# Gathering LoRA A's rows once in memory, loading down's weights one tile at a time, and reordering SyncE's loads and GpSimd's sums in a conditioned MLP

## The edit

Four things are changed. LoRA A's rows of down (eight batches, 16 rows of 2752) are copied once, early in the second half of the first stage, from the table into a scratch tensor `ad_scratch` in the order of use; each later load of them then takes eight DMAs of 32 rows x 4 pairs x 32 elements instead of 32 DMAs of 16 rows x 2 x 32. Each load of down's weights fills the buffer with one tile of all 32 groups by four DMAs, instead of half the groups of two tiles by eight, and the transposes of VectorE follow that layout. SyncE's loads in the down stage are written out in another order: moving operands stand further ahead, and LoRA A's and the weights' loads come between them. GpSimd takes the low part of A22 ahead of the moves T1, T3 and T2, and makes T4 only after S4's and the next unit's A11's low parts.

```diff
+    ad_d = nc.dram_tensor("ad_scratch", [4, 2 * R, F], F32, kind="Internal").ap()
         def first_group(t, q):
+            if t == FULL:
+                return FULL * NQ + q % 2
             return t // 2 * 8 + (q * 2 + t % 2 if t < FULL - 1 else q)
+        def batch_place(w):
+            return 2 * (1 - w % 2) + w // 2
...
             if item[0] == "Ag":
                 return 16
-            if item[0] == "D":
-                return 8 if item[1] < LAST else 4
             return 8 if item[0] == "G" and half_tile(item[1]) else 4
...
-                dst = turned_w[:, j, :, 2 * e:2 * e + 2, :].rearrange("p c q x -> p c (q x)")
-                V.transpose(dst.rearrange("p c (g i) -> p c g i", i=Q),
-                            src[:, :].rearrange("p (g c i) -> p c g i", g=16, c=2)).then_inc(w_turned.up(item), 1)
+                V.transpose(turned_w[:, j, e, :, :].rearrange("p q x -> p (q x)"), src[:, :]
+                            ).then_inc(w_turned.up(item), 1)
...
             def turn_ad(p):
-                eng.wait_ge(ad_loaded, ad_level(p))
+                eng.wait_ge(ad_loaded, 32 * NQ * (p + 1))
                 if p > 1:
                     eng.wait_ge(ad_lo, p - 1)
-                if p < LAST:
-                    V.transpose(Ad_turned[p % 2][:, :, :, :].rearrange("p c w r -> p c w r"),
-                                Ad_raw[:, :].rearrange("p (w c i) -> p c w i", w=4, c=2)).then_inc(ad_turned, 1)
-                    return
...
+                V.transpose(Ad_turned[p % 2][:, :, :, :], Ad_raw[:, :].rearrange("p (c w i) -> p c w i", c=2, w=4)
+                            ).then_inc(ad_turned, 1)
...
                 for q in range(NQ):
                     home = buf[q * Q:(q + 1) * Q, :]
-                    for c in range(2 if bb < LAST else 1):
-                        if bb < LAST:
-                            groups = slice(16 * e, 16 * e + 16)
-                            first = first_group(2 * bb + 1 + c, q) * Q
-                            dst = home.rearrange("i (g c f) -> i c g f", c=2, f=Q)[:, c]
-                        else:
...
-                        sp.dma_start(dst, rows[:, groups, first:first + Q]).then_inc(filled, 16)
+                    first = first_group(2 * bb + 1 + e if bb < LAST else (0, FULL)[e], q) * Q
+                    sp.dma_start(home.rearrange("i (g f) -> i g f", f=Q), rows[:, :, first:first + Q]
+                                 ).then_inc(filled, 16)
...
+                if p == 0:
+                    sp.wait_ge(ad_gathered, 16 * NB)
+                for c, tile in enumerate((2 * p + 1, 2 * p + 2) if p < LAST else (0, FULL)):
+                    for q in range(NQ):
+                        first = first_group(tile, q) * Q
+                        sp.dma_start(Ad_raw[q * Q:(q + 1) * Q, :].rearrange("r (c w i) -> r c w i", c=2, w=4)[:, c],
+                                     ad_d.rearrange("w r f -> r w f")[:, :, first:first + Q]
+                                     ).then_inc(ad_loaded, 16)
+
+            def gather_ad():
                 for b in range(NB):
-                    groups = a_down[0, bass.ds(l0[b], 1), :, :].rearrange("o r (g i) -> (o r) g i", i=Q)
...
-                    for q in range(NQ):
-                        first, second = (first_group(2 * p + 1 + c, q) for c in range(2))
-                        sp.dma_start(Ad_raw[q * Q + e * R:q * Q + (e + 1) * R, place:place + 2 * Q].rearrange(
-                            "r (c i) -> r c i", c=2), groups[:, first:second + 1:second - first, :]
-                            ).then_inc(ad_loaded, 16)
+                    sp.dma_start(ad_d[batch_place(b // 2), b % 2 * R:(b % 2 + 1) * R, :],
+                                 a_down[0, bass.ds(l0[b], 1), :, :].rearrange("o r m -> (o r) m")
+                                 ).then_inc(ad_gathered, 16)
...
             def load_sevens():
...
+                def some(first, last):
+                    for g in range(first, last + 1):
+                        load_moving(g)
+
+                some(3, 5)
+                load_ad(0)
+                load_ad(1)
+                load_moving(6)
+                load_down(("D", 2, 0))
+                some(7, 12)
+                load_down(("D", 2, 1))
+                load_down(("D", 3, 0))
+                load_down(("D", 3, 1))
+                for b in range(SEVENS - 1):
+                    g, p = 14 * b, 2 * b + 2
+                    if b > 0:
+                        load_down(("D", p, 0))
+                        load_down(("D", p, 1))
+                        load_moving(g + 7)
+                        load_down(("D", p + 1, 0))
+                        load_down(("D", p + 1, 1))
+                        some(g + 8, g + 12)
+                    load_ad(p)
+                    load_moving(g + 13)
+                    load_ad(p + 1)
+                    some(g + 14, g + 20)
+                g = 14 * (SEVENS - 1)
+                load_down(("D", LAST, 0))
+                some(g + 7, g + 8)
+                load_down(("D", LAST, 1))
+                some(g + 9, g + 12)
+                load_ad(LAST)
+                load_moving(g + 13)
+                load_full()
+                load_bd(("Bd", 0))
+                load_last()
+                load_bd(("Bd", 1))
...
+                    if item == ("Ag", 1, 1):
+                        gather_ad()
...
             def make_moves(U, which=("T1", "T3", "T2", "T4")):
...
                 elif u < FULL - 1:
                     w_low(U, "A12")
-                    make_moves(U - 1)
-                    for item in ("A22", "S4"):
-                        w_low(U, item)
+                    w_low(U, "A22")
+                    make_moves(U - 1, ("T1", "T3", "T2"))
+                    w_low(U, "S4")
                     w_low(U + 1, "A11")
+                    make_moves(U - 1, ("T4",))
                     b_low(U + 1)
...
-                        stationary = Ad[:, c, 2 * pr + p, :, :].rearrange("p l r -> p (l r)")
+                        stationary = Ad[:, c, batch_place(2 * pr + p), :, :].rearrange("p l r -> p (l r)")
```

More of the change, by code:

```diff
@@ L469, in build @@
         bd_lo = sem("bd_lo")
+        ad_gathered = sem("ad_gathered")
         ad_loaded, ad_turned, ad_hi, ad_lo = (sem(n) for n in ("ad_loaded", "ad_turned", "ad_hi", "ad_lo"))
@@ L487, in build @@
         A_PAIRS = [3, 1]
-        def ad_level(p):
-            return 16 * (4 * NB * (p + 1) if p < LAST else NB * (4 * LAST + 2))
         def wait_x1_low(eng, k, pr):
@@ L1089, in turn_ad @@
             def turn_ad(p):
-                eng.wait_ge(ad_loaded, ad_level(p))
+                eng.wait_ge(ad_loaded, 32 * NQ * (p + 1))
                 if p > 1:
                     eng.wait_ge(ad_lo, p - 1)
-                if p < LAST:
-                    V.transpose(Ad_turned[p % 2][:, :, :, :].rearrange("p c w r -> p c w r"),
-                                Ad_raw[:, :].rearrange("p (w c i) -> p c w i", w=4, c=2)).then_inc(ad_turned, 1)
-                    return
-                for w in range(4):
-                    for q in range(NQ):
[L1099 to L1103, removed]
+                V.transpose(Ad_turned[p % 2][:, :, :, :], Ad_raw[:, :].rearrange("p (c w i) -> p c w i", c=2, w=4)
+                            ).then_inc(ad_turned, 1)
             def add_step(b, tp, name):
@@ L1472, in load_down @@
                     home = buf[q * Q:(q + 1) * Q, :]
-                    for c in range(2 if bb < LAST else 1):
-                        if bb < LAST:
-                            groups = slice(16 * e, 16 * e + 16)
-                            first = first_group(2 * bb + 1 + c, q) * Q
-                            dst = home.rearrange("i (g c f) -> i c g f", c=2, f=Q)[:, c]
-                        else:
-                            groups = slice(0, 32)
-                            first = FULL * P + q % 2 * Q if e else first_group(0, q) * Q
-                            dst = home.rearrange("i (g f) -> i g f", f=Q)
-                        sp.dma_start(dst, rows[:, groups, first:first + Q]).then_inc(filled, 16)
+                    first = first_group(2 * bb + 1 + e if bb < LAST else (0, FULL)[e], q) * Q
+                    sp.dma_start(home.rearrange("i (g f) -> i g f", f=Q), rows[:, :, first:first + Q]
+                                 ).then_inc(filled, 16)
             def load_bd(item):
@@ L1514, in load_ad @@
                     sp.wait_ge(ad_turned, p)
-                for b in range(NB):
-                    groups = a_down[0, bass.ds(l0[b], 1), :, :].rearrange("o r (g i) -> (o r) g i", i=Q)
[L1517 to L1520, removed]
-                                     ).then_inc(ad_loaded, 16)
[L1522 to L1525, removed]
-                        first, second = (first_group(2 * p + 1 + c, q) for c in range(2))
-                        sp.dma_start(Ad_raw[q * Q + e * R:q * Q + (e + 1) * R, place:place + 2 * Q].rearrange(
```

(29 more changed lines are left out.)

## The computation

```python
def lora_add(base, inp, A, B):
    Ab = A[layer_idx][lora_indices]          # one of 16 adapters for each batch
    Bb = B[layer_idx][lora_indices]
    t = jnp.einsum('bri,bni->bnr', Ab, inp)
    return base + jnp.einsum('bor,bnr->bno', Bb, t) * SCALE
gate = lora_add(jnp.einsum('bnh,fh->bnf', x, W_gate), x, A_gate, B_gate)
up = lora_add(jnp.einsum('bnh,fh->bnf', x, W_up), x, A_up, B_up)
act = jax.nn.silu(gate) * up
down = lora_add(jnp.einsum('bnf,hf->bnh', act, W_down), act, A_down, B_down)
...
x = x + down
x = x + (x @ weight.T + bias + scale[:, None, None] * (x's LoRA of the second layer))
```

## Where the time went without the edit

| | |
|---|---|
| time, median of 3 | 1772.45 us (1770.03 to 1773.57) |
| the profiled execution | 1773.1 us, span 1771.4 us |
| mean granted TensorE clock | 0.963 |
| TensorE busy | 1598.7 us (90%) |
| VectorE busy | 1031.7 us (58%) |
| GpSimd busy | 938.5 us (53%) |
| ScalarE busy | 603.8 us (34%) |
| DMA | 187.67 MB, mean 106 GB/s, 169413 of 295416 packets under 512 B |
| chain that ended last | TensorE 62%, issue 14%, SyncE's queue 8%, VectorE 7%, GpSimd 5% |

### One profiled run, no edit

How to read it: one execution, slowest core, us unless ns; L and a number is a source line. 1 busy time by engine, 2 the same in 40 slices (tenths; PEclk the granted TensorE clock), 3 DMA queues, 4 the chain that set the end, 5 groups by cost and what they waited for, 6 DMA issues and landing times.

```text
span 1771.4 us, 21844 instructions
## 1 busy us (share of the span) xinstructions
PE 1598.7 (90%) x6820; PEld 1293.3 (73%) x6820; DVE 1031.7 (58%) x1060; ACT 603.8 (34%) x1043; POOL 938.5 (53%) x679
## 2 busy tenths in 40 slices
PE   6989999999999999999997566989799899799998
PEld 4777777777777777777776355768577687577886
DVE  5877666666777766666665234445445346865443
ACT  3644444444454444444443202212131223431110
POOL 5566666666657666666665325546373565451110
PEclk9999999999999999999998787989899899999999
DMA  8344434424442353443237422433433342103323
GB/s 160 84 122 122 143 116 139 129 93 127 125 114 87 120 179 111 131 154 96 95 94 210 144 62 76 110 82 100 112 98 86 108 107 85 42 17 70 70 56 63
DMA packets 295416, 187.67 MB, mean 106 GB/s; under 512 B 169413, under 2 KB 257477, under 8 KB 295109
## 3 DMA queue, kind: packets, MB, share of 16 engines
q1 hardware_dynamic: 233952, 122.28, 26.7%
q10 hardware_dynamic: 61220, 63.98, 10.9%
q0 software_dynamic: 128, 0.00, 0.0%
HBM read 131.11 MB, written 55.05 MB: 105 GB/s over the span
## 4 chain that ended last, share of the span: by engine, by line
PE 62%; issue 14%; SPq 8%; DVE 7%; POOL 5%; DMA 2%; ACT 2%; DVEq 0%; POOLq 0%; ACTq 0%
PE ps L2417 62%; SPq L1527 3%; POOL W L2207 2%; POOL keep L2234 1%; DMA raw<-in_L_cond_W_down_dram 1%; SPq L602 1%; DVE s L679 1%; SPq L1482 1%; POOL t_move L2236 1%; SPq L1447 1%; DVE s L686 1%; DVE ts L776 1%; ACT W L1683 1%; DVE vbuf L826 1%; SPq L1439 0%
## 5 line engine op out<-in xcount | busy, mean ns | idle before, releaser
L2417 PE MATMUL ps<-X_T,W 128*128 128x512 f32 x1944 | 460.3, 392 | 34.2 <-DVE vbuf L826 29.1
L2417 PEld LDWEIGHTS ps<-X_T,W 128*128 128x128 f32 x1944 | 364.3, 188 | 118.8 <-DVE vbuf L826 37.1
L2417 PE MATMUL ps<-X_B,W 128*128 128x512 f32 x1728 | 417.6, 391 | 15.5 <-ACT X_B L1712 14.0
L2417 PEld LDWEIGHTS ps<-X_B,W 128*128 128x128 f32 x1728 | 325.7, 189 | 84.8 <-issue 15.5
L2294 POOL TENSOR_TENSOR moving<-landed,moving 128x1024 fp32r<-128x1024 f32 x70 | 168.1, 2410 | 255.2 <-ACT moving L1939 255.2
L2417 PE MATMUL ps<-moving,Ws_S 128*128 128x512 f32 x960 | 235.7, 408 | 65.7 <-issue 43.6
L1116 DVE TENSOR_TENSOR acc<-acc,ps 128x1024 f32<-128x1024 f32 x140 | 169.6, 1217 | 197.3 <-PE ps L2417 197.1
L2207 POOL TENSOR_TENSOR W<-s,W 128x512 fp32r<-128x512 f32 x156 | 216.3, 1388 | 104.4 <-ACT W L1683 101.5
L2417 PEld LDWEIGHTS ps<-moving,Ws_S 128*128 128x128 f32 x960 | 190.4, 199 | 109.6 <-issue 45.5
L2417 PE MATMUL ps<-moving,Ws_A 128*128 128x512 f32 x720 | 178.0, 407 | 31.9 <-issue 21.1
L1939 ACT ACTIVATE moving<-landed 128x1024 fp32r<-128x1024 f32 x70 | 73.8, 1056 | 390.2 <-DMA landed<-moves_scratch 205.9
(11 more groups left out here) (168 smaller groups left out, 1932.7 us busy)
## 6 DMA issues: line engine op xcount, KB each, us to landing
raw<-in_L_cond_W_gate_dram SPq DMA_DIRECT2D x164, 128.0 KB, 2.8
raw<-in_L_cond_W_up_dram SPq DMA_DIRECT2D x164, 128.0 KB, 2.9
landed<-moves_scratch SPq DMA_DIRECT2D x40, 512.0 KB, 4.4
moves_scratch<-t_move ACTq DMA_DIRECT2D x60, 256.0 KB, 4.0
landed<-act_scratch SPq DMA_DIRECT2D x30, 512.0 KB, 4.6
raw<-in_x_dram SPq DMA_DIRECT2D x104, 128.0 KB, 2.8
act_scratch<-c21buf ACTq DMA_DIRECT2D x42, 256.0 KB, 2.4
raw<-in_L_cond_W_down_dram SPq DMA_DIRECT2D x160, 64.0 KB, 2.5
```

The lines of the kernel that those rows point to most:

```text
L2417: return nc.tensor.matmul(dst, stationary, moving, start=start, stop=stop, skip_group_check=True)
```

## Measured

Run time went down by 5.2%.

The changed kernel takes 1678.26 us (median of 4, 1677.23 to 1682.35), the kernel before 1771.91 us beside it. The ratio is 0.9476, with a 95% interval of 0.9457 to 0.9495: some 93 us less.

What follows compares the result with a forecast made beforehand. It took TensorE's gaps behind SyncE's queue in the down stage, with their clock loss, as the main bound, plus GpSimd's order: 1772 - 97 - 20 = 1655 us, with 1637 to 1685 us holding it 8 times in 10.

Steps and rivals of the forecast that it cites:

- main cause: Down stage: TensorE's gaps come from SyncE's queue, held 15.81 us by each 32-DMA load of LoRA A's rows; eight DMAs take 4 us.
- The order: SyncE's loads in the down stage: moving operands placed ahead of LoRA A's loads no longer wait; no separate size given.
- case for a slower kernel: Down stage: larger DMAs block SyncE's queue as long as before, operands wait behind untransposed weights; about 1785 us, slower 0.02.
- the likeliest case: Whole kernel: 1655 us, from 97 us saved in the down stage and 20 us in the gate and up stage.
- The size of the down stage: Down stage and its start: 97 us saved, from some 75 us of gaps and about 22 us of clock.
- 75 us of gaps: TensorE from 950 to 1400 us: some 75 of 100 us of gaps go; 10 stay at the start, 15 in the first block.
- The clock term: TensorE from 950 to 1400 us: about 22 of the 30 us lost to the granted clock go with the gaps.
- The half as many issues for down's weights: Down stage: loads of down's weights take half as many issues; no size of its own given.
- GpSimd's order: Gate and up stage: A22's low part ahead of the moves returns 20 us of TensorE's 26.4 us wait for vbuf.
- The gather costs nothing visible there: Gate and up stage: copying LoRA A's rows once into scratch adds no visible time.

## Afterwards

### Why the prediction was right on the main cause, and which steps missed

The prediction was 1655 us, faster by 117 us, with 1637 to 1685 us as its range. The kernel took 1678.26 us, 94 us less. The direction and the range held. The sum was 23 us too large: the down stage gave 83.5 instead of 97 us, as gaps stayed in its later blocks that were put at nothing, and the gate and up stage 11.0 instead of 20 us, as the gather was put at nothing.

**The main cause, right.** The prediction said that the gaps of TensorE in the down stage came from SyncE's queue, where a load of LoRA A's rows held everything behind it for 16 us with 32 small DMAs. The kernel before with only these loads changed (one gather, then eight DMAs each, the bytes of each load unchanged) fell by 65 us, from 1777.8 to 1713.2 us on the same chip, and its down stage from 537.0 to 470.9 us: 33.8 us in the first of its five blocks and 32.4 us in the later ones. Taken back out of the changed kernel, the same part cost 54.4 us of that stage. It is by far the largest part of the 94 us. The Trainium skill says in "DMA: Bandwidth & Descriptors", section "Issuing engines are not separate DMA queues", that the sequencer's time to start a DMA is usually small relative to the DMA itself. For one DMA the trace has about 0.5 us in the queue and a median of 1.6 us from issue to landing, less but not small; what counted was that 32 of them in a row held the queue for 15.8 us, ten times what one took to land. Eight of them hold it for 3.8 us. That is 0.49 and 0.47 us each, so their number made the difference, and not the table or the scratch tensor as their source.

**The order, wrong as a gain.** The prediction took it that "the operands that stand ahead of it now no longer wait at all", as part of the gain. With the changed loads but SyncE's old order the down stage lasted 454.7 us, with the new order 460.3 us; the whole kernels took 1676.5 and 1678.3 us (0.943 and 0.948 of the kernel before, with intervals that overlap), no difference that is clear of the noise. The new order made the first block 10.5 us shorter and the later ones 16.1 us longer. In those it puts the next weights behind operands whose slots open late. VectorE takes its work in order: it stops at a transpose whose weights are not there, 5.4, 3.5 and 2.9 us in one block, and the additions that TensorE needs come late. The wait on SyncE's queue had become a wait on VectorE of 27.7 us in all. The prediction named operands held behind weights that VectorE has not transposed, as half of its case for a slower kernel; what TensorE came to wait for is the reverse, weights held behind operands, and the likeliest case gave the order no cost at all. With one weight load moved ahead of an operand, 6.4 us of the stage came back.

**The size of the down stage, too large.** Predicted were 97 us: 75 us of gaps and 22 us of clock. Measured are 66.2 us of gaps, with the shorter wait ahead of the first matmul (59.5 + 6.7), and 17.3 us of clock, together 83.5 us. The prediction let 25 us of gaps stay: 10 us at the start, 15 us in the first block, none in the later blocks. What stayed was 4.1 us ahead of the first matmul, 10.5 us in the first block and 19.0 us in the later ones. So the term that was missing is that of the later blocks, and two that were too large hid half of it. The clock term has the right sign and nearly the right size. The granted clock of the stage follows its gaps: 0.90 with 89.0 us of them (the kernel before), 0.93 with 73.3 us (the changed kernel with the 32-DMA loads), 0.96 with 37.7 us (the kernel before with the eight-DMA loads) and 0.97 with 29.5 us (the changed kernel). The half as many issues for down's weights, which the prediction named without a price, brought 16.2 us in the old order.

**GpSimd's order, right in cause and size.** The prediction said 20 us, as VectorE's transpose of the up weights would no longer wait for a subtraction behind three moves. With that order put back the gate and up stage ended 20.2 us later, at 961.6 instead of 941.4 us, and VectorE's wait ahead of the transposes was 55.3 us again instead of 4.7 us. The cost of the gather hid it: against the kernel before, the stage ended only 11.0 us earlier.

**"The gather costs nothing visible there", wrong.** Eight copies of 16 rows hold SyncE's queue for 5.3 us just ahead of the weights with which the second half of the stage begins, at a place where VectorE is already waiting for them: its wait for the first weights is 8.57 us, and 2.50 us with the gather 14 units later. The kernel before with the gather and its loads added ended the stage 8.2 us later. In the changed kernel the second half of the stage took 466.5 us with the gather at its start, 458.3 us with the gather 14 units later and 457.5 us with none. 20.2 less some 9 us is the 11.0 us seen. The prediction put the gather at nothing and gave no reason; what stands behind the copies in the queue decides their cost.

### What to carry to other kernels

Count DMAs in a queue, not bytes: here each took about half a microsecond of the queue, of 4 KB (15.8 us for 32) as of 128 KB (2.3 us for four), so that 32 small ones held up every load behind them. Gathering the scattered rows once, for 5.3 us of the queue, paid as they are then loaded eleven times. Before loads are reordered, read which engine waits for each of them in its own program order; a load that is late for a transpose stops the additions behind it, and with them TensorE, as a late operand does. A new order can gain in the first block and lose in all later ones, so read it block by block. A one-time copy belongs where nothing behind it in the queue is being waited for.

### What the runs showed of the hardware

A sum of VectorE slows down beside GpSimd. In the gate and up stage the same instruction, a sum of TG and TU over 128 x 512, has a median of 685 ns before and 1775 ns after (views of tile s, ns as min/median/max; before, then after):

```profile
L686 DVE TENSOR_TENSOR s<-TG,TU x33: 661/685/1783, 153.9 to 890.5; 128x512 f32<-128x512 f32 x33
```

```profile
L689 DVE TENSOR_TENSOR s<-TG,TU x33: 682/1775/1781, 149.7 to 880.4; 128x512 f32<-128x512 f32 x33
```

GpSimd's new order moved its subtractions to where this sum is; the sum of TG and s in the same views went the other way, from a median of 990 ns to 684 ns. The timeline of the changed kernel has the two engines at once, and GpSimd's subtraction, with a median of 1.29 us, takes 1.74 us as well:

```profile
614.79 1.74 POOL L2203 TENSOR_TENSOR W<-TG,W 128x512 fp32r<-128x512 f32 x1
...
615.30 1.77 DVE L689 TENSOR_TENSOR s<-TG,TU 128x512 f32<-128x512 f32 x1
```

The Trainium skill states in "GPSIMD Engine Reference", section "1. Specifications", that GpSimd shares its SBUF interfaces with VectorE and contends with its instructions that have two SBUF inputs; this instruction has two, and the trace agrees, with 685 against 1775 ns. This sum comes right before vbuf, and TensorE still waits up to 0.6 us there: GpSimd's new order gave back most of the wait, not all.
